# Residual rows of a wide layer by transposing DMAs instead of identity matmuls, on eight cores

**Profiler page.** One profiled execution on the slowest core, in us unless ns is written; L12 is line 12 of the kernel. 1 busy time (PEld: TensorE's weight loads), 2 busy tenths in 40 slices (PEclk: granted clock), 3 DMA queues, 4 the chain that ended last, 5 costly groups with the idle time before them and its releaser, 6 DMA issues.

```text
span 2327.7 us, 41083 instructions; the slowest of 8 cores (2319.9 to 2327.7 us)
## 1 busy us (share of the span) xinstructions
PE 2267.4 (97%) x15056; PEld 1156.2 (50%) x15056; DVE 997.3 (43%) x1432; ACT 806.1 (35%) x1361; POOL 322.7 (14%) x291
## 2 busy tenths in 40 slices
PE   7999999999989999999999999999999999999997
PEld 3444444444555555555556664444444444444443
DVE  2410000005989999999957752222221212111212
ACT  0001100000989999999988860000010100000111
POOL 3011011011200000000058840000000000000001
PEclk9999999999999999999999999999999999999999
DMA  9967676563965444445577875322239655222477
GB/s 159 169 112 124 103 113 109 82 108 64 153 76 65 65 66 66 65 63 99 99 151 278 279 239 188 125 86 78 77 117 292 202 176 177 74 74 76 135 228 259
DMA packets 106557, 306.58 MB, mean 132 GB/s; under 512 B 13312, under 2 KB 50176, under 8 KB 96256
## 3 DMA queue, kind: packets, MB, share of 16 engines
q0 software_dynamic: 56544, 102.84, 30.7%
q1 hardware_dynamic: 43632, 156.56, 22.1%
q10 hardware_dynamic: 6192, 44.57, 5.6%
HBM read 352.23 MB, written 79.69 MB: 186 GB/s over the span
## 4 chain that ended last, share of the span: by engine, by line
PE 92%; ACT 3%; issue 2%; DMA 2%; POOL 0%; DVE 0%; ACTq 0%; DVEq 0%; SPq 0%; POOLq 0%
PE acc L37 90%; ACT arena L542 1%; PE acc L816 1%; DMA arena<-wkT 1%; DMA arena<-wbb_d 1%; DMA arena<-xrow 0%; ACT arena L516 0%; ACT arena L524 0%; PE acc L413 0%; POOL arena L768 0%; ACT arena L1056 0%; ACT arena L1068 0%; POOL arena L111 0%; PE acc L419 0%; ACT arena L1084 0%
## 5 line engine op out<-in xcount | busy, mean ns | idle before, releaser
L37 PE MATMUL acc<-arena 128*128 128x512 bf16 (+2 forms) x13952 | 2240.6, 319 | 46.8 <-DMA arena<-wkT 14.0
L37 PEld LDWEIGHTS acc<-arena 128*128 128x128 bf16 x13952 | 1091.2, 98 | 1132.3 <-issue 109.6
L476 DVE TENSOR_REDUCE arena<-acc 128x1 f32<-128x1024 f32 x512 | 591.4, 1214 | 30.5 <-PE acc L37 27.9
L542 ACT ACTIVATE arena<-acc 128x512 bf16<-128x512 f32 x1024 | 548.0, 605 | 29.3 <-PE acc L37 15.7
L1123 ACT ACTIVATE arena<-arena,epsc 128x1 f32<-128x1 f32 x16 | 4.7, 295 | 870.1 <-DVE arena L1042 867.0
L1032 DVE TENSOR_TENSOR arena<-acc,arena 128x512 bf16<-128x512 f32 x96 | 65.5, 689 | 443.5 <-PE acc L37 443.4
L236 DVE TENSOR_TENSOR arena<-acc,arena 128x512 bf16<-128x512 f32 x32 | 21.8, 690 | 394.9 <-PE acc L37 394.9
L787 POOL TENSOR_SCALAR arena<-arena 128x2048 f32<-128x2048 bf16 x15 | 30.7, 2048 | 916.9 <-ACT arena L1129 895.7
L768 POOL TENSOR_TENSOR arena<-arena 128x1024 f32<-128x1024 f32 x64 | 149.2, 2361 | 27.5 <-DMA arena<-xrow 27.4
L1027 DVE TENSOR_TENSOR acc<-acc,arena 128x512 f32<-128x512 f32 x32 | 22.1, 692 | 281.1 <-PE acc L37 281.1
L254 ACT ACTIVATE arena<-acc,bk_sb 128x512 bf16<-128x512 f32 x24 | 16.2, 688 | 338.5 <-PE acc L37 338.5
(11 more groups left out here) (64 smaller groups left out, 399.0 us busy)
## 6 DMA issues: line engine op xcount, KB each, us to landing
arena<-wbb_d SPq DMA_DIRECT2D x176, 512.0 KB, 3.7
arena<-xrot POOLq DMA_DIRECT2D x95, 512.0 KB, 6.0
wbb_d<-wbT POOLq DMA_DIRECT2D x32, 1024.0 KB, 11.5
arena<-xrow SPq DMA_DIRECT2D x32, 1024.0 KB, 8.2
out<-arena ACTq DMA_DIRECT2D x30, 1024.0 KB, 10.0
x2T_d<-arena ACTq DMA_DIRECT2D x12, 1024.0 KB, 10.2
arena<-x2T_d SPq DMA_DIRECT2D x24, 512.0 KB, 6.9
arena<-c_bB SPq DMA_DIRECT2D x22, 256.0 KB, 6.1
```

The source lines that it names most:

```text
L37: return pe.matmul(o, l, r, start=st, stop=sp, skip_group_check=True)
L476: dve.reduce_max(a[:, m:m + 1], S[i % 2], AX.X, negate=True).then_inc(s_sr, 1)
L542: act.activation(probs[s % 6][:, k * 512:k * 512 + 512], R[r % NE], AF.Exp).then_inc(s_exp, 1)
```

**Timings so far.**

- time, median of 3 runs: 2328.63 us (2327.42 to 2330.28)
- the profiled execution: 2329.27 us, span 2327.7 us on core 3
- spans of the 8 cores: 2319.9 to 2327.7 us, granted clock 0.996 to 0.997
- TensorE busy, 1500 to 2200 us: 100 us in each 100 us, granted clock 1.00
- VectorE busy there: 12.67 to 25.07 us in each 100 us
- DMA share there: 0.24 to 0.72
- identity matmuls of the layer: x384, all of tiles that aren't kept

**Task.**

```python
# per row block of 2048 tokens, width 4096; x is the layer's input
x = layernorm(x + attn(x))                        # stages before, 8 heads
base = x @ W_base.T + b_base                      # 4096 x 4096
probs = softmax(x @ W_router.T); top 2 of 8 experts, weights normalised
h = einsum('nd,erd->ner', x, A_stack) * combine[..., None]     # rank 16
lora = einsum('ner,eor->no', h, B_stack) * 2.0
out = layernorm(x + base + lora)                  # the stage that is changed
```

**Change tried.** The residual rows of the twelve tiles are fetched by transposing DMAs from x2T_d into the columns of r2 that the step will fill. ScalarE issues them, from the middle of the step before on, and VectorE adds the bias and then these rows, as it does for the kept tiles. In the last step tiles 14 and 15 keep their identity matmuls. A tile's scaling on GpSimd and VectorE takes (x - mean) * rstd with the negated mean from VectorE, and both halves of a tile are stored as soon as they are scaled. The last tile's 512 columns are made in two halves of 256, in two banks, and it is scaled and stored in six pieces.

```diff
@@ -600,7 +600,7 @@
     wbf = [B(O_KTA + 8192 + i * 2048, 2048) for i in range(4)] + [B(O_V + i * 2048, 2048) for i in range(2)]
     wlast = [x2T[m // 2][:, (m % 2) * 2048:(m % 2) * 2048 + 2048] for m in range(8)]
     ost = [F(O_KTA, 2048), F(O_KTA + 4096, 2048), F(O_WO, 2048), F(O_QT, 2048)]
-    fst6, fmv, flns = small[:, 0:384], small[:, 384:400], small[:, 400:432]
+    fst6, fmv, flns = small[:, 0:390], small[:, 392:408], small[:, 408:440]
 
     d_bo = nc.alloc_semaphore("o_dbo")
     d_ar = nc.alloc_semaphore("o_dar")
@@ -625,6 +625,7 @@
     s_he = nc.alloc_semaphore("o_he")
     d_br = nc.alloc_semaphore("f_dbr")
     d_x = [nc.alloc_semaphore("f_dx%d" % i) for i in range(16)]
+    d_rt = [Ring(nc, "f_dr%d" % j, 1) for j in range(8)]
     d_w = Ring(nc, "f_dw", NR)
     d_wl = Ring(nc, "f_dwl", 8)
     d_bb = Ring(nc, "f_dbb", 2)
@@ -636,6 +637,7 @@
     f_st = nc.alloc_semaphore("f_st")
     f_mv = nc.alloc_semaphore("f_mv")
     f_ln = nc.alloc_semaphore("f_ln")
+    f_nm = nc.alloc_semaphore("f_nm")
     s_oa = nc.alloc_semaphore("f_oa")
     s_od = nc.alloc_semaphore("f_od")
     s_ol = nc.alloc_semaphore("f_ol")
@@ -651,6 +653,16 @@
     def loads(q):
 
         return (q < 8 and q not in KEPT) + (q >= 8) * (1 + (q - 8 not in KEPT))
+
+    def by_pe(s, q):
+        return q not in KEPT and s == STEPS - 1
+
+    def rows_n(q, k):
+        return k + (8 if q >= 8 and q - 8 not in KEPT else 0)
+
+    def rows_wait(eng, q, k):
+        if k >= 0:
+            d_rt[q % 8].wait(eng, rows_n(q, k))
 
     def turned(eng, n):
 
@@ -746,17 +758,23 @@
                         load_x(q, f)
         load_bb(STEPS - 1)
 
-        def last_store(i):
-            sp.dma_start(out.ap()[TILE[15] * 128:TILE[15] * 128 + 128, i * 1024:i * 1024 + 1024],
-                         ost[2 + i // 2][:, (i % 2) * 1024:(i % 2) * 1024 + 1024]
-                         ).then_inc(d_o.sem(30 + i // 2), 16)
+        def last_store(a, b):
+            i, r = a // 2048, TILE[15] * 128
+            sp.dma_start(out.ap()[r:r + 128, a:b], ost[2 + i][:, a - 2048 * i:b - 2048 * i]
+                         ).then_inc(d_o.sem(30 + i), 16)
 
         sp.wait_ge(s_ol, 1)
-        last_store(2)
+        last_store(2368, 2944)
+        sp.wait_ge(s_oa, 16)
+        last_store(0, 512)
         sp.wait_ge(s_od, 16)
-        last_store(1)
+        last_store(1184, 2048)
+        sp.wait_ge(s_oa, 17)
+        last_store(512, 1184)
         sp.wait_ge(s_ol, 2)
-        last_store(3)
+        last_store(2944, 4096)
+        sp.wait_ge(s_od, 17)
+        last_store(2048, 2368)
 
     def bias(pool, t):
         if t == 0:
@@ -782,15 +800,19 @@
         for q in range(15):
             j = q % 8
             v = flns[:, 4 * j:4 * j + 4]
-            pool.wait_ge(f_ln, 4 * q + 4)
+            pool.wait_ge(f_nm, q + 1)
+            pool.wait_ge(f_ln, 3 * q + 2)
             d_o.wait(pool, 2 * q + 1 - 4)
-            pool.tensor_scalar(ost[(2 * q + 1) % 4], r2[j][:, 2048:4096], v[:, 1:2],
-                               v[:, 3:4], ALU.mult, ALU.add).then_inc(s_od, 1)
+            pool.tensor_scalar(ost[(2 * q + 1) % 4], r2[j][:, 2048:4096], v[:, 2:3],
+                               v[:, 1:2], ALU.add, ALU.mult).then_inc(s_od, 1)
         v = flns[:, 28:32]
-        pool.wait_ge(f_ln, 64)
-        d_o.wait(pool, 26)
-        pool.tensor_scalar(ost[2][:, 1024:2048], r2[7][:, 1024:2048], v[:, 1:2],
-                           v[:, 3:4], ALU.mult, ALU.add).then_inc(s_od, 1)
+        pool.wait_ge(f_nm, 16)
+        pool.wait_ge(f_ln, 47)
+        for n, a, b in ((26, 1184, 2048), (27, 2048, 2368)):
+            d_o.wait(pool, n)
+            i = a // 2048
+            pool.tensor_scalar(ost[2 + i][:, a - 2048 * i:b - 2048 * i], r2[7][:, a:b], v[:, 2:3],
+                               v[:, 1:2], ALU.add, ALU.mult).then_inc(s_od, 1)
 
     def tensor(pe):
         def piece(t, c):
@@ -871,7 +893,7 @@
             if dc == 16 and s == FIRST[q] and q not in KEPT:
                 pe.wait_ge(d_x[2 * (q % 8) + 1], 16 * loads(q))
             x = x2T[q % 8][:, dc * 128:dc * 128 + 128]
-            own = q not in KEPT and dc // 4 == s % 8
+            own = by_pe(s, q) and dc // 4 == s % 8
             part_of = pf[q % 8][:, (dc % 4) * 128:(dc % 4) * 128 + 128]
             if own and dc > 0:
                 mm(pe, part_of, x, id16[:], False, False)
@@ -882,6 +904,18 @@
                 i = mm(pe, part_of, x, id16[:], False, False)
             if q == active[s][-1]:
                 i.then_inc(s_wu, 1)
+
+        def last_half_columns(h):
+            s, b = STEPS - 1, pf[7] if h == 0 else pf[0]
+            for dc in range(32):
+                x = x2T[7][:, dc * 128:dc * 128 + 128]
+                i = mm(pe, b[:, 0:256], x, wlast[dc // 4][:, (dc % 4) * 512 + 256 * h:(dc % 4) * 512 + 256 * h + 256],
+                       dc == 0, False)
+                if dc // 4 == s % 8 and (dc % 4) // 2 == h:
+                    mm(pe, b[:, (dc % 2) * 128:(dc % 2) * 128 + 128], x, id16[:], False, False)
+            c = (s % 8) * 512 + 256 * h
+            mm(pe, b[:, 0:256], hsT[:, TILE[15] * 128:TILE[15] * 128 + 128], br_bf[:, c:c + 256], False, True
+               ).then_inc(s_pf, 1)
 
         for t in range(NT + 4):
             for c in range(8):
@@ -910,6 +944,10 @@
             if s == STEPS - 1:
                 for q in active[s]:
                     begin(s, q)
+                    if q == 15:
+                        last_half_columns(0)
+                        last_half_columns(1)
+                        continue
                     for dc in range(32):
                         slab(s, q, dc)
                     ranked(s, q)
@@ -996,24 +1034,38 @@
             if t < NT:
                 mean_var(t)
 
-        def last_half():
-            v = flns[:, 28:32]
-            dve.wait_ge(f_ln, 64)
+        def last_tile():
+            s, v, m = STEPS - 1, flns[:, 28:32], fmv[:, 14:16]
+            n, c = evac[s, 15], s % 8
+            for h in range(2):
+                cols = slice(c * 512 + 256 * h, c * 512 + 256 * h + 256)
+                dve.wait_ge(s_pf, n + h + 1)
+                dve.tensor_tensor(r2[7][:, cols], (pf[7] if h == 0 else pf[0])[:, 0:256],
+                                  bBc[s % 2][:, 256 * h:256 * h + 256], ALU.add).then_inc(f_r, 1)
+                dve.wait_ge(f_r, n + h + 1)
+                at = 48 * 7 + (6 * c if h == 0 else 48)
+                dve.bn_stats(fst6[:, at:at + 6], r2[7][:, cols]).then_inc(f_st, 1)
+            dve.wait_ge(f_st, n + 2)
+            dve.wait_ge(s_oa, 8)
+            dve.bn_aggr(m, fst6[:, 336:390]).then_inc(f_mv, 1)
+            dve.wait_ge(f_mv, 16)
+            dve.tensor_scalar(v[:, 2:3], m[:, 0:1], -1.0, None, ALU.mult).then_inc(f_nm, 1)
+            dve.wait_ge(f_nm, 16)
+            dve.wait_ge(f_ln, 47)
             d_o.wait(dve, 27)
-            for f in range(2):
-                dve.tensor_scalar(ost[3][:, f * 1024:f * 1024 + 1024],
-                                  r2[7][:, 2048 + f * 1024:3072 + f * 1024], v[:, 1:2],
-                                  v[:, 3:4], ALU.mult, ALU.add).then_inc(s_ol, 1)
+            for a, b in ((2368, 2944), (2944, 4096)):
+                dve.tensor_scalar(ost[3][:, a - 2048:b - 2048], r2[7][:, a:b], v[:, 2:3],
+                                  v[:, 1:2], ALU.add, ALU.mult).then_inc(s_ol, 1)
 
         dve.wait_ge(s_te, NT)
         dve.wait_ge(s_tv, 3 * NT)
         dve.wait_ge(s_tr, 4 * NT)
         kept_done = 0
+        ended = 0
         for s in range(STEPS):
             c = s % 8
-            ended = []
             d_bb.wait(dve, s)
-            for group in ([[q] for q in active[s]] if s == STEPS - 1 else [active[s]]):
+            for group in ([[14]] if s == STEPS - 1 else [active[s]]):
                 for q in group:
                     n, j = evac[s, q], q % 8
                     k = s - FIRST[q]
@@ -1023,7 +1075,9 @@
                         dve.wait_ge(f_mv, q - 7)
                         dve.wait_ge(s_oa, q - 7)
                         dve.wait_ge(s_od, q - 7)
-                    if q in KEPT:
+                    if q not in KEPT and not by_pe(s, q):
+                        rows_wait(dve, q, k)
+                    if not by_pe(s, q):
                         dve.tensor_tensor(pf[j], pf[j], bBc[s % 2], ALU.add).then_inc(f_b, 1)
                         kept_done += 1
                         dve.wait_ge(f_b, kept_done)
@@ -1041,9 +1095,11 @@
                             dve.wait_ge(s_oa, q - 7)
                         dve.bn_aggr(fmv[:, 2 * j:2 * j + 2], fst6[:, 48 * j:48 * j + 48]
                                     ).then_inc(f_mv, 1)
-                        ended.append(q)
-            if 15 in ended:
-                last_half()
+                        dve.wait_ge(f_mv, ended + 1)
+                        dve.tensor_scalar(flns[:, 4 * j + 2:4 * j + 3], fmv[:, 2 * j:2 * j + 1],
```

(56 more changed lines are left out.)

**Predicted.** TensorE was taken to bound the stage. From 2328.6 us, removed identity matmuls took 20.3 off, VectorE's adds put 2 on and the new end took 1.3 off: 2309.0 us, predicted as 2309 us, range 2303 to 2318 us.

**After the run.** Slower: a run takes 1.0% more time than it did.

The changed kernel takes 2351.44 us (median of 4 runs, 2348.98 to 2351.92) against 2328.63 us before (median of 3 runs); the ratio is 1.0100, 95% interval 1.0088 to 1.0112. It is 23 us slower, where 19.6 us less was forecast. The profiled execution took 2348.98 us, with spans of 2338.5 to 2347.3 us. Some executions of the kernel before and of the experiments were 2 to 18% longer, with a lower granted clock on the cores of one or both dies; all times and ratios here leave them out.

A forecast was written before the change was run, and what follows sets the result against it.

The forecast's parts named there:

- The step that failed: Residual rows: the 94 transposing transfers start half a step to a whole step ahead and should land in time.
- The strongest rival: Transfers queued behind tile stores, or slow themselves, land 3 us late in 12 steps, weights delayed; about 2345 us; slower 0.09.
- The transposing form: Added traffic: 94 transposing transfers of 128 KB, 12 MB in some 800 us, expected to land in time.
- An identity matmul: TensorE's stream: each identity matmul takes about 0.054 us, so the 376 removed save 20.3 us.
- A term too small: Step ends: VectorE's two adds of 0.70 us per tile should add about 2 us in steps 19 and 20.
- with five or more tiles they hide: Step ends: the 1.5 us of adds hide with five or more tiles, not with four or three.
- The end: Last tile: halved columns save 0.7 us, different scale folding 0.7 us; six stores give some back; 1.3 us less counted.

**Why the prediction was wrong.**

**The main cause.** ScalarE runs its program in order, and in it the rows of the next step stand behind the scaling and the stores of the tiles that end in this one. After a step in which tiles end the transposing transfers are issued beside the stores of these tiles (2 MB each), land up to some 25 us later instead of 3.8 us, and in three steps of four or five tiles that was too late: VectorE can't add, and TensorE waits. Its waits for the second add rose from 2.1 to 37.5 us. With nothing changed but that the rows are issued ahead of the finished tiles, the waits were 6.8 us and the kernel took 2313.8 instead of 2351.4 us, which is 0.6% under the kernel before. With the order left and the stores cut to 16 of 2048 columns it took 2314.9 us. Thus late issue and heavy stores together cost some 37 us, and neither does alone. In that time the transposing form has a part of some 13 us (below).

**The step that failed: "They start half a step to a whole step ahead, so I expect them to land in time."** The prediction put the waits for the transfers at nothing. On core 2 that held in 16 of the 19 steps that have such transfers (2 to 20), but not in steps 8, 9 and 19, right behind ended tiles. ScalarE's wait for the middle of the step before is there, but it gets to it late, because the finish of a tile waits for the step's very end. On core 2 the first transfer of step 8 (steps count from 0), right behind the step in which tiles 0 to 2 end, was issued at 1751 us; the step's first product was ready at 1761 us, and some rows came at 1779 us. The diff showed this order, and in the trace of the kernel before, the stores of these tiles (core 3, 1725 to 1785 us) took 13.4 us to landing:

```profile
out<-arena ACTq DMA_DIRECT2D x8, 1024.0 KB, 13.4
```

**The strongest rival had the mechanism, not the size or place.** It named transfers held up by tile stores, 3 us in each of 12 steps, giving 2345 us, and put it at 9%. The loss sat around three steps of 22, 15.2 us at step 8, 6.0 us at step 9 and 10.7 us at step 19 with most of another 5.5 us behind it, all of them short and right behind ended tiles. It also blamed the shared queue. With the stores issued by GpSimd on a queue of its own, 2346.3 us were measured, so a shared queue is at most 5 of the 37 us. Taking another queue was no cure. The Trainium skill says the same in DMA: Bandwidth & Descriptors, Rules for kernel authors: spreading DMAs over several issuing engines doesn't help, since all run on the same 16 DMA engines. This case's trace agrees: on separate queues the four transfers of step 8 took 27.8 us to landing, in one queue 28.4 us (core 3).

**The transposing form.** It was priced like any 128 KB. In quiet stretches that is right (3.8 us, against 4.1 us for plain transfers). With plain transfers in the same places the kernel took 2334.2 us; from step 1 on its cores took 13 us less than those of the changed kernel. Four issues after step 7 took 1.94 us where transposing ones took 24.25 us. The Trainium skill states in Advanced Engine Details and Errata, X-Bar Transpose (TRN2), that transposing DMAs are as fast as regular ones. The traces agree on the time to landing, in quiet stretches and, within some microseconds, behind the stores of step 7 (25.4 against 25.5 us on core 2). They don't for the kernel as a whole, where the measured 13 us decide, nor for the issues under load. Why the issues of this form take so long there stays open, and whether they alone make the 13 us.

**The clock.** The forecast had no term for it. Where TensorE had waited, its granted clock fell to the lower level, 1.2 of 2.4 GHz. Windows of core 2 (stretch, us, busy us and count by engine, granted clock, DMA share, GB/s):

```profile
1765.00:1778.00 13.00, 0.61 (x3) 0.10 (x1) 1.39 (x2) 0.00 (x0) 0.00 (x0) 0.60 1.05 257
1778.00:1782.00 4.00, 3.42 (x8) 0.98 (x9) 2.99 (x5) 0.00 (x0) 0.00 (x0) 0.50 0.29 54
1782.00:1786.00 4.00, 3.95 (x13) 1.54 (x13) 3.69 (x8) 1.40 (x4) 0.91 (x1) 0.66 0.02 4
1786.00:1800.00 14.00, 13.95 (x65) 6.33 (x65) 0.86 (x2) 1.49 (x1) 1.14 (x1) 1.00 1.04 204
```

What that costs shows in step 9's 165 matmuls, first in the changed kernel, then with the rows issued first:

```profile
1780.44 38.73 PE L37 MATMUL acc<-arena 128*128 128x512 bf16 x165 [0.52 <-DVE arena L1084]
```

```profile
1766.85 35.91 PE L37 MATMUL acc<-arena 128*128 128x512 bf16 x165 [0.38 <-DVE arena L1084]
```

That is 2.8 us more in the stretch behind one wait of 12.5 us, on top of the wait; the granted clock is 0.50 from 1778 to 1782 us and 1.00 again from 1786 us on. Over the layer on core 2, issuing the rows first took 30.7 us off the waits for the second add (37.5 - 6.8) and 35.9 us off the time from step 1 on; the clock is part of the 5 us between the two, how much of it was not read.

**What was right.** An identity matmul was priced at 0.054 us of TensorE's stream. From step 10 to step 18 the change saved 402.94 - 391.66 = 11.3 us, where 55 passes of a tile through a step lost four identity matmuls each, 220 x 0.054 = 11.9 us, less a short wait for VectorE. TensorE did bound the stage.

**A term too small.** VectorE's two adds were to cost about 2 us more of waits, in steps 19 and 20 with four and three tiles. With the rows in time the waits were 6.8 us, 4.7 us more than before. After steps 19 and 20 they were 2.2 us, as forecast. The rest stood where the prediction had none: 0.38 us after each of steps 8, 9 and 10, which "with five or more tiles they hide" had ruled out, and 1.4 us after steps 7 and 18, in which tiles end, so that fewer tiles are left for the next step. With the rows first the layer so saved 15.7 us from step 1 on (884.9 against 900.6 us on average), where the whole sum had 19.6.

**The end.** Forecast as 1.3 us less. With the identity matmuls put back and all the rest of the change kept, the stretch from the last add did shrink by 1.4 us on core 2, but the kernel took 2327.7 us against 2326.7 us before (ratio 1.0000): nothing gained, with 3.6 us of new waits for weights on core 2 just before the end.

**What to carry to other kernels.**

When a transfer moves onto an engine's queue, read what stands ahead of its issue in that engine's program, and at which time that is released: a wait that is written for the middle of a step is passed only when the work before it is. Price a transfer by its time to landing in the stretch where it will run, not by its median over the kernel, and compare it with the length of the shortest step that follows. Issuing ahead of a burst of stores was worth 37 us here, another queue for the stores 5 us.

**What the runs showed of the hardware.**

Transposing transfers of 128 KB are issued in 1.24 us and land in 3.8 us while the DMA engines have room, but four issues took 24 us and landings 25 us once stores and weights filled the engines (DMA share 1.05 from 1765 to 1778 us). Plain transfers there were issued in 0.5 us each and took 25.5 us to landing, nearly the same. Stores of full size on GpSimd's software queue and on ScalarE's hardware queue slowed the transposing transfers alike, 27.8 and 28.4 us to landing on core 3. After a wait of TensorE of 12.5 us the granted clock was 0.50, and the 165 matmuls behind it took 2.8 us longer.
